# Two decoder layers on one core: first-weight copies on ScalarE, result copies and two rows' preparation on VectorE, key parts in twelve writes

### Which function is being tuned?

```
x = x + xattn0(layernorm(x), ctx)   # q, k of rmsnorm(h); softmax over ctx and causal self; gated by sigmoid
x = x + moe(layernorm(x))           # 8 experts, the best 2 of each position:
                                    #   y = gelu(u @ w1[e]) @ w2[e]; out = sum of weight * y
x = x + xattn1(layernorm(x), ctx)   # 16 heads of 8: softmax(q k / sqrt(8), mask) v, then w_o
x = x + ffn1(layernorm(x))          # 128 -> 512 -> 128, fixed-point rounding, piecewise linear gelu
```

### What was edited?

It has four parts. ScalarE copies the first weights of each expert block, and VectorE copies the blocks' results, in four buffers instead of three. Each key part is written as two transfers of 64 partitions. VectorE prepares rows 0 and 1 of the second layer, and the steps of their statistics, transpose and query, 8, 12 and 14 for every row before, become 1, 3 and 5 for these two rows and 7, 10 and 14 for the later ones. SyncE issues seven and ScalarE five of row 0's query writes, instead of six each; GpSimd gathers row 1 in two halves, and rows 2 and 3 before it starts on the turns.

```
-    OT_AT, ONT_AT, WO_AT, STATS_AT, MT_AT, VT_AT, Q_AT = (1, 2), 4, 5, 8, 12, 12, 14
+    OT_AT, ONT_AT, WO_AT, MT_AT = (1, 2), 4, 5, 12
+    def query_steps(t):
+        return (1, 3, 5) if t < -1 else (7, 10, 14)
-    UB, YB, PB = 4, 3, 3
+    UB, YB, PB = 4, 4, 3
...
-        kd_written = [signal(f"kd_written{a}", 16 * len(PARTS)) for a in range(2)]
+        kd_written = [signal(f"kd_written{a}", 16 * 2 * len(PARTS)) for a in range(2)]
...
                     for r, (_, kp) in enumerate(PARTS):
-                        sp.dma_start(kd[r0, :, DK * r:DK * (r + 1)].rearrange("o d (g k) -> o (d g) k", k=K),
-                                     kparts[r0 % 2][:, 2 - kp]).then_inc(kd_written[r0 % 2].sem, 16)
+                        for o in range(2):
+                            sp.dma_start(kd[r0, o, DK * r:DK * (r + 1)].rearrange("d (g k) -> (d g) k", k=K),
+                                         kparts[r0 % 2][64 * o:64 * (o + 1), 2 - kp])\
+                              .then_inc(kd_written[r0 % 2].sem, 16)
...
             gather(0)
+            gather(1, (0,))
             power("x2", 0).then_inc(rstd_ready["x2"].sem, 1)
-            gather(1)
+            gather(1, (1,))
+            power("x2", 1).then_inc(rstd_ready["x2"].sem, 1)
+            for r in range(2, 4):
+                pool.wait_ge(*x2_ready.upto(r - 2))
+                gather(r)
...
-                if c is not None:
-                    if c:
-                        add_experts(c)
-                        layer_input(c)
+                if c is not None and c >= 2:
+                    add_experts(c)
+                    layer_input(c)
                     if c + 2 < B:
                         pool.wait_ge(*x2_ready.upto(c))
                         gather(c + 2)
-                    if c:
-                        query_parts(c)
+                    query_parts(c)
...
+            def first_weights(n):                                   # ScalarE
+                expert = a.value_load(eb_i[0:1, n:n + 1], min_val=0, max_val=(E - 1) * H)
+                copy(w1s[n % 2][:], w1[:, bass.ds(expert, H)]).then_inc(w1s_ready.sem, 1)
...
+            for n in range(2):
+                first_weights(n)
             for n in range(NB):
                 a.wait_ge(*hid.filled(n))
                 if n >= 2:
                     a.wait_ge(*yr_.filled(n - 2))
                 a.activation(glT[n % 2], hid.slot(n), ACT.Gelu).then_inc(hid.free(n), 1)
-                if n >= 1:
-                    out_block(n - 1)
-            out_block(NB - 1)
+                if n + 2 < NB:
+                    first_weights(n + 2)
...
             for n in range(-2, NB):                                 # VectorE
                 if 0 <= n + 2 < NB:
-                    expert = v.value_load(eb_i[0:1, n + 2:n + 3], min_val=0, max_val=(E - 1) * H)
+                    v.wait_ge(*uTr.filled(n + 2))
                     if n >= 0:
                         v.wait_ge(*hid.filled(n))
-                    v.tensor_copy(w1s[n % 2][:], w1[:, bass.ds(expert, H)]).then_inc(w1s_ready.sem, 1)
-                    v.wait_ge(*uTr.filled(n + 2))
                     v.tensor_copy(uTs[n % 2][:], uTr.slot(n + 2)).then_inc(uTr.free(n + 2), 1)
+                if n >= 0:
+                    v.wait_ge(*yr_.filled(n))
+                    if n >= YB:
+                        v.wait_ge(*ys_stored[n % YB].upto(n // YB - 1))
+                    v.tensor_copy(ybs[n % YB], yr_.slot(n)).then_inc(yr_.free(n), 1)
                 combine_table(n)
                 prepare_mask(n)
...
-                    if c is not None and m == STATS_AT:
+                    if c is not None and m == query_steps(t)[0]:
                         rows = x_all[:, c * QT:(c + 1) * QT]
-                        if c == 0:
-                            v.wait_ge(*y_in[0].upto(0))
+                        if c < 2:
+                            v.wait_ge(*y_in[c].upto(0))
                             ...
                         statistics("x2", rows)
-                        if c == 0:
-                            normalise("x2", 0, rows, ul, ul_ready)
+                        if c < 2:
+                            if c:
+                                v.wait_ge(*misc.filled(("vT", c - 1)))
+                            normalise("x2", c, rows, ul, ul_ready)
...
-                        if c == 0:
-                            parts = qparts[0]
+                        if c < 2:
+                            parts = qparts[c]
```

More of the change, by code:

```diff
@@ L349, in build @@
                     misc_uses.append(("mT", t + 1))
-                if c is not None and m == VT_AT:
+                if c is not None and m == query_steps(t)[1]:
                     misc_uses.append(("vT", c))
-                if c is not None and m == Q_AT:
+                if c is not None and m == query_steps(t)[2]:
                     misc_uses.append(("q", c))
@@ L419, in build, with query_stack @@
         MASKROWS = 16 * 2 * 2 * SETS
-        def query_stack(queue, n, o):
-            for r, (qp, _) in enumerate(PARTS):
-                row = 64 * o + DK * r
+        def query_stack(queue, n, parts):
+            for k in parts:
+                o, r = divmod(k, len(PARTS))
+                qp, row = PARTS[r][0], 64 * o + DK * r
                 queue.dma_start(qsts[n % SETS][row:row + DK], qparts[n % 2][64 * o:64 * (o + 1), qp])\
@@ L526, in _ @@
                     sp.wait_ge(*qparts_ready.upto(n))
-                    for o in range(2):
-                        if n or o:
-                            query_stack(sp, n, o)
+                    query_stack(sp, n, range(0 if n else 5, 2 * len(PARTS)))
                 if 0 <= t + 1 < B:
@@ L641, in values, with gather @@
                     .then_inc(vst_ready.sem, 1)
-            def gather(r):
-                for a in range(2):
+            def gather(r, choices=(0, 1)):
+                for a in choices:
                     for i in range(QT):
@@ L729, in turned0 @@
                     .then_inc(wide.free(("pT", r, i)), 1)
[L731 to L735, removed]
             for t in TURNS0:
@@ L774, in _ @@
                                  ACT.Tanh, scale=0.5).then_inc(small.free(("gate", r0)), 1)
+            w1 = ew1[:].rearrange("p e h -> p (e h)")
+            def first_weights(n):
+                expert = a.value_load(eb_i[0:1, n:n + 1], min_val=0, max_val=(E - 1) * H)
+                copy(w1s[n % 2][:], w1[:, bass.ds(expert, H)]).then_inc(w1s_ready.sem, 1)
+            a.wait_ge(late_in, 16 * 4)
+            a.wait_ge(*table_ready.upto(0))
+            for n in range(2):
+                first_weights(n)
             for n in range(NB):
@@ L806, in _ @@
                     a.wait_ge(*qparts_ready.upto(0))
-                    query_stack(a, 0, 0)
+                    query_stack(a, 0, range(5))
                 for m in range(STEPS):
@@ L1084, in combine_table @@
                     v.tensor_tensor(wb[:], wa[:], ed[:], ALU.mult).then_inc(weights_ready, 1)
-            w1 = ew1[:].rearrange("p e h -> p (e h)")
-            v.wait_ge(late_in, 16 * 4)
-            v.wait_ge(*table_ready.upto(0))
             for n in range(-2, NB):
                 if 0 <= n + 2 < NB:
-                    expert = v.value_load(eb_i[0:1, n + 2:n + 3], min_val=0, max_val=(E - 1) * H)
+                    v.wait_ge(*uTr.filled(n + 2))
                     if n >= 0:
                         v.wait_ge(*hid.filled(n))
-                    v.tensor_copy(w1s[n % 2][:], w1[:, bass.ds(expert, H)]).then_inc(w1s_ready.sem, 1)
-                    v.wait_ge(*uTr.filled(n + 2))
                     v.tensor_copy(uTs[n % 2][:], uTr.slot(n + 2)).then_inc(uTr.free(n + 2), 1)
+                if n >= 0:
[3 more added lines that the diff above has]
+                    v.tensor_copy(ybs[n % YB], yr_.slot(n)).then_inc(yr_.free(n), 1)
                 combine_table(n)
@@ L1145, in _ @@
                                             misc.slot(use)[:, 0:QT * D], ALU.add).then_inc(misc.free(use), 1)
-                    if c is not None and m == STATS_AT:
+                    if c is not None and m == query_steps(t)[0]:
                         rows = x_all[:, c * QT:(c + 1) * QT]
-                        if c == 0:
-                            v.wait_ge(*y_in[0].upto(0))
+                        if c < 2:
+                            v.wait_ge(*y_in[c].upto(0))
                             for a, w in enumerate((wa, wb)):
                                 for i in range(QT):
-                                    last = v.scalar_tensor_tensor(out=rows[:, i], in0=yin[0][:, a, i],
-                                                                  scalar=w[:, i:i + 1], in1=rows[:, i],
+                                    k = c * QT + i
+                                    last = v.scalar_tensor_tensor(out=rows[:, i], in0=yin[c][:, a, i],
+                                                                  scalar=w[:, k:k + 1], in1=rows[:, i],
```

### Where does the old version spend its time?

The page is one execution under the profiler, slowest core; times in us unless marked ns, Lnnn a source line. Parts: engine busy times, 40 slices in busy tenths (PEclk is TensorE's granted clock), DMA queues, the critical chain, the costliest instruction groups (busy, mean ns, idle before and its releaser), DMA issues.

```text
span 669.6 us, 10836 instructions
## 1 busy us (share of the span) xinstructions
PE 471.6 (70%) x3546; PEld 295.1 (44%) x3546; DVE 402.0 (60%) x974; ACT 277.5 (41%) x554; POOL 202.3 (30%) x333
## 2 busy tenths in 40 slices
PE   4928645787318379992298998988999988557644
PEld 2716533675317378991012333333333332345534
DVE  2633434554643856431288878988879940478984
ACT  1423223133202123340003767767767888244431
POOL 6312213545360920003767345451330000111000
PEclk9978768878857779996555989988979989777877
DMA  7941442212113116731211113141221000000000
GB/s 227 290 179 66 163 180 83 84 56 66 62 55 84 32 33 140 145 81 41 55 40 26 27 31 66 26 82 41 42 50 24 3 3 1 1 8 8 17 16 16
DMA packets 43141, 44.35 MB, mean 66 GB/s; under 512 B 4415, under 2 KB 36814, under 8 KB 42318
## 3 DMA queue, kind: packets, MB, share of 16 engines
q1 hardware_dynamic: 40606, 39.24, 21.0%
q0 software_dynamic: 2048, 4.20, 2.4%
q10 hardware_dynamic: 432, 0.20, 0.2%
HBM read 19.80 MB, written 20.38 MB: 60 GB/s over the span
## 4 chain that ended last, share of the span: by engine, by line
PE 35%; DVE 32%; SPq 12%; POOL 6%; issue 5%; ACT 5%; DMA 4%; DVEq 0%; POOLq 0%; ACTq 0%
DVE mx L1104 14%; SPq L484 6%; PE ps L1379 5%; PE ps L1491 5%; PE ps L1392 4%; PE ps L1432 4%; DVE w1s L1094 3%; PE ps L1416 3%; DMA xin<-in_x_dram 3%; PE ps L1257 2%; POOL routed_dram L587 2%; PE ps L1536 2%; SPq L452 2%; ACT pT L796 2%; SPq L458 2%
## 5 line engine op out<-in xcount | busy, mean ns | idle before, releaser
L1104 DVE TENSOR_REDUCE mx<-ps 128x1 f32<-128x512 f32 x256 | 160.8, 684 | 28.4 <-PE ps L1416 26.5
L796 ACT ACTIVATE pT<-ps 128x512 f32<-128x512 f32 x256 | 139.2, 598 | 38.9 <-PE ps L1432 35.5
L1491 PE MATMUL ps<-pT,vst 128*32 128x256 f32 x1024 | 88.4, 419 | 2.5 <-ACT oraw L714 0.8
L1416 PE MATMUL ps<-kst,qst 49*128 49x512 bf16 x256 | 72.7, 438 | 20.5 <-DVE mx L1104 10.4
L571 POOL TENSOR_TENSOR veps_x<-mv_x,eps 128x2 f32<-128x2 f32 x32 | 6.3, 197 | 238.2 <-DVE mv_x L883 238.1
L1432 PE MATMUL ps<-qst,kst 52*128 52x256 bf16 x512 | 53.7, 288 | 6.6 <-ACT pT L796 6.2
L1379 PE MATMUL ps<-uTs,w1s 128*128 128x128 f32 x312 | 45.6, 293 | 17.4 <-DVE uTs L1096 17.2
L646 POOL DMA_INDIRECT yin<-expert_out_dram,comb_i x32 | 31.5, 986 | 77.8 <-DMA expert_out_dram<-oraw 69.1
L1379 PEld LDWEIGHTS ps<-uTs,w1s 128*128 128x128 f32 x312 | 41.1, 205 | 19.9 <-DVE uTs L1096 18.8
L780 ACT ACTIVATE hm<-ps 128x512 f32<-128x512 f32 x39 | 23.3, 596 | 61.8 <-PE ps L1379 61.7
L1432 PEld LDWEIGHTS ps<-qst,kst 52*128 52x128 bf16 x512 | 16.8, 95 | 67.5 <-issue 64.5
(11 more groups left out here) (260 smaller groups left out, 875.8 us busy)
## 6 DMA issues: line engine op xcount, KB each, us to landing
routed_dram<-qst SPq DMA_DIRECT2D x16, 512.0 KB, 5.5
k_stack_dram<-kparts SPq DMA_DIRECT2D x48, 128.0 KB
kst<-k_stack_dram SPq DMA_DIRECT2D x16, 384.0 KB, 4.8
qst<-qparts SPq DMA_DIRECT2D x90, 32.0 KB
oraw<-routed_dram SPq DMA_DIRECT2D x39, 64.0 KB, 2.0
expert_out_dram<-oraw SPq DMA_DIRECT2D x39, 64.0 KB, 1.7
ctxn<-in_ctx_dram SPq DMA_DIRECT2D x8, 256.0 KB, 6.5
ew<-in_L_ffn_w_dram SPq DMA_DIRECT2D x1, 2048.0 KB, 9.5
```

Source lines behind the costliest of these rows:

```text
L796: a.activation(pT1[:, (t * STEPS + m) % PB, o].rearrange("p j s -> p (j s)"), sT.slot((t, m, o)), ACT.Exp, scale=scale1).then_inc(sT.free( ...
L1104: last = v.tensor_reduce(mx1[:, i, o, g:g + 1], s1.slot((r, n, o)), AX_X, ALU.max)
L1416: mm(s, qst[own, g, i * P:(i + 1) * P], kst[own, g], start=not masked, stop=True)\
L1491: last = mm(ov.slot((b, g))[32 * j:32 * j + 32], vsts[b % 2][:, k, 4 * g + j, :], pT1[:, (b * STEPS + m) % PB, j % 2, j // 2, :], start=(k ...
```

### How fast was the old version?

| what | before |
|---|---|
| median of 3 runs | 671.3 us (671.25 to 675.23) |
| profiled execution | 671.55 us, its span 669.6 us |
| busy PE / DVE / ACT / POOL | 471.6 / 402.0 / 277.5 / 202.3 us |
| share of the span | 70% / 60% / 41% / 30% |
| key writes, `k_stack_dram<-kparts` | 48 issues of 128.0 KB |
| copies of first weights on DVE, L1094 | 39, 32.6 us busy, 836 ns mean |
| block results on ACT and other copies, L714 | 71, 23.3 us busy, 328 ns mean |

### Did it help?

New time over old: 0.936, so faster.

| | before | after |
|---|---|---|
| median | 671.27 us | 629.16 us (627.74 to 630.41) |
| ratio to before, of the means of the runs | | 0.936, interval 0.9316 to 0.9403 |
| profiled execution; its span | 671.55; 669.6 us | 630.41; 628.6 us |
| last scatter of routed rows has landed | 199.91 us | 175.95 us |
| first expert product to first gather | 204.00 to 307.57: 103.6 us | 180.06 to 281.65: 101.6 us |

The kernel is faster by 42 us. In the two traces the span is 41.0 us shorter: 24.0 in the first layer, 2.0 in the expert blocks, 4.0 at the start of the second layer and 11.1 in its later rows (rounded, with less than 0.1 us between the stages). The last stage is unchanged. The trace of the kernel after is that of its slowest execution, 630.41 us.

A forecast was written before the change was run, and what follows sets the result against it. In each of three stages something other than TensorE was taken to hold the pace: key writes, expert blocks, second layer's start. 671.3 - 17 - 2 - 4 = 648 us, 8 in 10 between 629 and 661.

The forecast's parts named there:

- GpSimd's fills no longer in the way: Expert blocks: faster case in which the fills hold no VectorE operation; stage gains about 15 us, kernel about 635 us.
- Key writes: First layer, SyncE's queue: twelve writes of 64 partitions at the query writes' price cut the chain's 40 us; 17 us gained.
- Expert blocks: Weight copy runs on ScalarE, but line 1082 on VectorE is likely held by GpSimd's fills instead; 2 us gained, chance 0.6.
- Start of the second layer: VectorE prepares the second row, its queries made before the units, so eight maxima end near 335.5; 4 us gained.
- The later steady rows: Second layer after its start: left as they are, with no term in the sum.

### Why was the prediction wrong?

The forecast was 648 us, 23 less than before, with a range from 629 to 661; the measured 629.16 us, 42 less, lies at the range's edge. That it does is luck: the one faster way that the forecast named, GpSimd's fills no longer in the way, for about 635 us, did not come about. Of the 19 us that the forecast fell short, 11 are in the later rows of the second layer, which it put at nothing, and 7 in the key writes, which it sized too small.

The main cause of the measured gain is the form of the key writes: with them alone put back to six transfers of 128 partitions into a destination of two halves, the kernel took 653.91 us, 24.7 us more. The second is the transpose step of the layer input: with that step alone put back from 10 to 12 it took 638.64 us, 9.5 us more (on another chip; against the kernel before on that chip it is 8 us, an estimate from the ratios). The loads of x that the chain of work waited for in the first layer, before the change and then after it (start, duration):

```profile
39.12 8.44 DMA xin<-in_x_dram
106.98 8.92 DMA xin<-in_x_dram
```

```profile
36.66 2.46 DMA xin<-in_x_dram
```

- **Key writes, 17 us forecast, 24.0 measured to the last scatter: the mechanism was right, the size off.** The forecast took the 6% of the span that the chain of work gives to the key writes on SyncE's queue, some 40 us, took 18 off it by the price of writes of 64 partitions, and stopped at 17. It left out the loads of x queued behind those writes, which had 3% on the same chain: one took 8.44 us to land, another 8.92. After the change one such load stands in the chain, with 2.46 us; from its end at 39.12 us on, the chain of the first layer after the change holds no key write and no load of x any more, and the last scatter lands at 175.95 us instead of 199.91. How the 7 us more divide between the writes and the loads no run separated. The price taken was near (0.67 us a write, 0.75 measured), but it isn't one for the number of partitions: six writes of the same 128 partitions into a contiguous stack hold the queue 0.75 us each in an early row, not 2.5, and the kernel took 629.47 us. While the two-halves form is written, the DMA engines are 0.14 busy at 51 GB/s; with the contiguous form, in a row where the clearing of the routing buffer no longer runs beside it, 0.78 at 252 GB/s. The Trainium skill, "DMA: Bandwidth & Descriptors", section "Why a DMA increments its semaphore by 16 and not by 1", says that a transfer is spread over the largest number of engines up to 16 that divides both sides' outermost dimensions; by that a destination of two halves gets two, 0.125 of 16, and the trace agrees with 0.14.
- **Expert blocks, 2 us forecast, 2.0 measured: right, and for the reason given.** That it is 2.0 and not 3 is one trace's: in four others with the same expert blocks the stage took 100.5 to 100.7 us, against 103.6 before and 101.6 after. The weight copy, held 16.36 us by GpSimd's fills, was traded for a 128x16 scalar operation held 14.84 us by the same fills, until 0.03 us after they ended. Written as a sum of two tiles, it took 0.17 us amid the fills, the stage 92.5 us instead of 101.6, and the kernel 616.97 us: some 9 us that the swap of copies could have brought were lost to that one instruction. The Trainium skill, "SBUF — State Buffer", section "SBUF: two separate sides", says that a VectorE operation in a two-port mode and a GpSimd operation exclude each other, and that a two-input one collides only with a GpSimd operation that reads SBUF; fills read nothing, and the trace agrees with 0.17 us.
- **Start of the second layer, 4 us forecast, 4.0 measured: right.** The forecast was that the maxima would run unbroken from the first once VectorE prepares row 1. The row it read for the wait before the change, TensorE's 9.97 us for queries ahead of 330.26, is the wait for row 0's; the wait for row 1 stands at 335.24 in the same trace, 1.68 us for GpSimd's layer input. With row 1 prepared on GpSimd again, and the gathers in their old order, the kernel took 633.17 us, 4.0 more, and the unbroken maxima began 31.9 us after the first gather instead of 23.2 (4.8 of the difference is that eight maxima are done by then). The 4.0 us of the whole time are within the noise; the trace from the first gather to the end is 3.7 us longer, clear of the other traces. The preparation and the order of the gathers were not separated.
- **The later steady rows, left as they are in the forecast, at nothing and without a reason: the step that failed.** Four of them took 25.7 to 28.4 us each before the change and take 25.1 after it; the second layer from its ninth maximum to the last stage is 11.1 us shorter. Before, the transposes of the maxima and of the layer input stood in one step and used one bank in turn: TensorE, already behind VectorE's maxima, waited 0.47 us more for ScalarE's copy, and in three of the four rows the granted clock then fell from 1.00 to 0.50, 1.2 GHz, for some 3 to 7 us of the row (an estimate from the rows' mean clocks, 0.94 and 0.88). With the layer input's transpose at step 10, TensorE still waits there, 0.69 us for GpSimd, but the waits are apart and the clock stays at 1.00 in these rows. Putting that transpose back brought the long rows back; with the statistics put back as well, 638.25 us, nothing more was lost. Both lengthen the trace from the first gather to the end from 347.0 us to 358.3 and 358.4, which is the whole of the 11. A row with the common step whose clock stayed at 1.00 took 25.70 us in the kernel before and 25.70 and 25.80 in these two runs, some 0.6 us over 25.1; so of the 8.7 us that the four rows before lost, about 2.4 are wait and 6.3 go with the lower clock, an estimate. That the one bank is what matters, and not the step's place otherwise, was read from the waits; no run gave the transpose a bank of its own.

The parts undone one by one, 24.7 + 9.1 + 4.0 us, and the 2.0 read for the expert blocks, add to 39.8 of the 42.1 us.

### What carries over to other kernels?

Where a DMA queue is on the chain, read the DMA share beside it: here a queue that was held while the DMA engines stood at 0.14 was a question of the transfer's form, not of its size, and the loads queued behind it were part of the price. Before an instruction is taken off an engine because another engine holds it, look for the next instruction of the same kind on that engine; here it inherited the wait almost whole. A step that is only moved, with no work added or removed, may still be worth its own term: here two transposes in one step and one bank cost a wait and, in most rows, TensorE's clock.

### What was not expected of the hardware?

- GpSimd's fills followed each other without a gap for 17.3 us (196.80 to 214.14), six instructions, and the waiting VectorE operation, a scalar operation on 128x16, got no turn between them; it ended 0.03 us after the last. With that operation written as a sum of two tiles, the next scalar operation, the mask's, held from 203.75, likewise passed the seam between the two kinds of fill at 205.5 and ended at 209.63, when the fills were done at 209.08. Not every operation on one SBUF tile was held: a reciprocal of 128x16 took 0.25 us amid the fills.
- Short waits alone stood before half speed: in one steady row of the kernel before, TensorE was busy 4.04 of 5.00 us and 1.07 of 1.60 us before the granted clock fell to 0.50. In a row of the kernel after, with 2.65 of 3.60 us and 1.43 of 1.90, it did not fall, and neither did it in a row before the change with the same two transposes in one step (25.70 us at 1.00). What decides between them no run shows.
